# A third place for the even chunks' splits, and another order of the softmax steps in the ramp of a GNN and expert-FFN kernel

## The chip, the core and the metric

The kernel runs on one core of a Trainium2 chip. The metric is the device time of one execution in microseconds; the median of 3 runs before the change is 1020.13 us (1019.84 to 1020.68). Engine names are those of the profile: PE is the matrix engine, PEld its weight load, DVE the vector engine, ACT the scalar engine, POOL GpSimd, SP the engine that issues most transfers.

## What is computed

Two layers with a residual each, on x of 1354 rows by 256 (N = 128 experts, D = 256):

```python
x = x + _L0_gnn_ref(_layernorm(x), adj, ...)        # mask @ x / deg, two linear maps, relu
x = x + _L0_ffn_ref(_layernorm(x)[None], ...)[0]

def _L0_ffn_ref(x, positions, scales, value_weight, out_W, out_b):
    distances = jnp.linalg.norm(x[:, :, None, :] - positions[None, None, :, :], axis=-1)
    attn = jax.nn.softmax(scales / (distances + 0.1), axis=-1)
    out = jnp.einsum('btn,btd,nde->bte', attn, x, value_weight)
    return out @ out_W.T + out_b
```

Nearly all of the time is the einsum: each of 128 experts' 256x256 matrices is multiplied with all tokens, and the product is scaled by a token's weight for that expert and added up.

## The kernel before, in words

**Tiles, sets, chunks.** The 1354 tokens are 11 tiles of 128 (the last, tile 10, has 74). Tiles 0 to 2 are "plain". Tiles 3 to 10 form four pairs, `SETS`: set 0 is tiles 3 and 4, set 1 is 5 and 6, set 2 is 7 and 8, set 3 is 9 and 10. The experts go two at a time, 64 chunks. For one set and one chunk PE makes 7 block products in place of 8 (`PRODUCTS`, L58, Strassen's scheme in Winograd's form), each of them three matmuls of 256 columns, since every fp32 operand is split into a high and a low part: high x high, high x low, low x high (`set_products`, L1235 on). A plain tile takes 6 matmuls of 512 columns for each chunk (`plain_products`, L1223 on).

**Who does what for a chunk.** SP loads the experts into `v_raw[b]`, b = chunk mod 2. POOL makes the mixed blocks `v_mix` (`mix_experts`). ACT makes the high parts (`high_raw`, `high_mix`), POOL the low parts (`low_raw`, `low_mix`; the latter counts `v_made`). DVE reads each set's products out of PSUM in four instructions of 128x640, scaled by the attention weight, and adds them up (`add_first`, `add_second`; `set_half`, `set_rear`, `set_added`). ACT scales the plain products, POOL adds them. The four sets share PSUM in two halves, so set n waits for `set_added` of set n-2 at its start and for `set_rear` of set n-1 ahead of its seventh product. Even chunks' splits live in `v_hi0` and `v_lo0`, odd chunks' in the space of `w12` and `y_lo`, which is free once the first layer is done.

**The order around the change.** Every engine's program is written out by hand. The first layer's aggregation runs in a loop over tiles (`for s in range(TILES)`), and the second layer's preparation of tile s-1 or s-2 is threaded into it: normalization (`deviation`, `norm`), transposes (`turn_tile`), copies (`turned_tokens`), dot products with the positions (`cross_products`), on ACT square distances and square roots (`distances`), on DVE scales over distances and their maximum (`interactions`), on ACT the exponentials (`exponent`), on DVE the reciprocal of their sum (`invert_total`), on ACT the weights (`weights`, in the order of `WEIGHED`). POOL makes `z_norm` of each tile from DVE's `scale2`, and the mixed tokens (`mix_tokens`, `low_tokens`, which counts `pair_made`). The square root and the exponential need different tables of ACT, so ACT gathers exponentials into batches.

The **ramp** is the part after the aggregation in which chunks 0 and 1 are worked off in the order `RAMP` (set, chunk): (0,0), (1,0), (0,1), (1,1), (2,0), (3,0), (2,1), (3,1), numbered 0 to 7 below ("ramp set n"), since sets 2 and 3 get their tokens last. Ramp set 1 is issued in two pieces, because tile 8's dot products still lie in a bank that two of its products need. Behind the ramp a loop over pairs of chunks runs to the end. Lines that matter below: POOL L458 to L503, ACT L729 to L817, DVE L1030 to L1060, PE L1320 to L1344.

```python
                pool.wait_ge(scale2, s + 1)
                nc.gpsimd.tensor_scalar(z_norm[0:r, s:s + 1], mv[0:r, s, 1:2], rstd[0:r, s:s + 1], rstd[0:r, s:s + 1],
                                        ALU.mult, ALU.mult).then_inc(z_norm_made, 1)
...
                if s == LAST:
                    pool.wait_ge(v_hi_mix, 2)
                    low_mix(1)
```

Of the kernel before, what the change touches and what calls it, by code (L numbers as in the profile page):

```python
# [63 lines left out]
def gnn_ffn(nc, x, adj, W_self, b_self, W_nb, b_nb, W_comb, b_comb,  # L64
# [22 lines left out]
    with ctx:  # L87
# [270 lines left out]
        def _(pool):  # L358
# [44 lines left out]
            def low_raw(b, parts=1):  # L403
                for n in range(parts):
                    e = slice(n * PAIR // parts, (n + 1) * PAIR // parts)
                    nc.gpsimd.tensor_tensor(v_lo[b][:, 0:4, e].rearrange("p j n c -> p n j c"),  # L406
                                            v_raw[:, b, e].rearrange("p n (j c) -> p n j c", j=4),
                                            v_hi[b][:, 0:4, e].bitcast(F32).rearrange("p j n c -> p n j c"),
                                            ALU.subtract)

            def low_mix(b, parts=1):
                for n in range(parts):
                    at, hi = slice(n * 4 // parts, (n + 1) * 4 // parts), slice(4 + n * 4 // parts, 4 + (n + 1) * 4 // parts)
                    last = nc.gpsimd.tensor_tensor(v_lo[b][:, hi], v_mix[:, at], v_hi[b][:, hi].bitcast(F32), ALU.subtract)  # L414
                last.then_inc(v_made, 1)
# [36 lines left out]
            low_raw(0)  # L452
# [35 lines left out]
            for t in range(EARLY_RESIDUALS // 2):  # L488
                residual(t)
# [15 lines left out]
            with nc.Fori(1, CHUNKS // 2 - 1, engines=[mybir.EngineType.Pool]) as i:  # L505
                for b in range(2):
# [16 lines left out]
                    low_raw(1 - b)  # L523
# [15 lines left out]
            low_raw(1)  # L539
# [41 lines left out]
        def _(act):  # L581
# [147 lines left out]
            for s in range(TILES):  # L729
# [30 lines left out]
                elif s == 9:  # L760
# [7 lines left out]
                    for t in (3, 4):  # L768
                        exponent(t)
# [649 lines left out]
```

## Time and profile before

| | |
|---|---|
| median of 3 runs | 1020.13 us |
| the profiled execution's own time | 1018.67 us |
| its span, first to last instruction | 1016.9 us |
| PE busy | 1001.0 us (98%) |
| DVE busy | 906.6 us (89%) |
| POOL busy | 772.5 us (76%) |
| ACT busy | 358.1 us (35%) |
| mean granted clock of PE | 0.998 |

A busy time is the sum over an engine's instructions; the end of a matmul is modelled, so PE's share is high wherever matmuls follow each other. The profiled execution lies 1.46 us below the median. Times given as a moment (at 93.87) are microseconds from the start of the span.

### The profile page before, as it was taken

The numbers are of one execution on the slowest core, as the hardware profiler recorded it, in microseconds if no ns is written. First come the engines' busy times: TensorE is split into PE (matmuls) and PEld (weight loads), VectorE is DVE, ScalarE is ACT, GpSimd is POOL, SyncE is SP. The second block draws the span as 40 slices with busy tenths as digits, with TensorE's granted clock in tenths as the row PEclk, the third lists the DMA queues.
The fourth block names the chain that finished last, engine by engine and source line by source line (L and its number), as shares of the span: only waits on it lengthen the run. The fifth ranks groups of instructions, "written<-read, shape, count | busy, mean of one in ns | idle before, by whom it ended". The sixth has DMA issues, their size and how long they took to land.

```text
span 1016.9 us, 20546 instructions
## 1 busy us (share of the span) xinstructions
PE 1001.0 (98%) x7200; PEld 936.6 (92%) x7200; DVE 906.6 (89%) x1271; ACT 358.1 (35%) x756; POOL 772.5 (76%) x672
## 2 busy tenths in 40 slices
PE   8998999999999999999999999999999999999997
PEld 7897899999999999999999999999999999999996
DVE  5888899999999999999999999999999999999996
ACT  3668433333233332333323333233332333323322
POOL 3447788777787777877778777787777877778764
PEclk9999999999999999999999999999999999999999
DMA  7420011111110111111111111110111111111001
GB/s 248 165 66 22 22 41 41 22 40 41 41 41 23 39 41 41 41 24 38 41 41 41 23 39 41 41 41 26 36 41 41 41 25 37 41 41 41 21 1 56
DMA packets 23573, 45.66 MB, mean 45 GB/s; under 512 B 1830, under 2 KB 5306, under 8 KB 23556
## 3 DMA queue, kind: packets, MB, share of 16 engines
q1 hardware_dynamic: 22980, 44.39, 14.6%
q10 hardware_dynamic: 576, 1.05, 0.4%
q8 instruction: 10, 0.16, 0.1%
q14 instruction: 7, 0.06, 0.0%
HBM read 44.05 MB, written 1.39 MB: 45 GB/s over the span
## 4 chain that ended last, share of the span: by engine, by line
PE 91%; DVE 5%; ACT 2%; DMA 1%; issue 1%; SPq 0%; DVEq 0%; ACTq 0%
PE ps L1248 20%; PE ps L1249 20%; PE ps L1247 20%; PE ps L1229 9%; PE ps L1230 9%; PE ps L1228 9%; DMA b_cols<-in_L_gnn_b_nb_dram 1%; DVE attn L1006 1%; PE ps L1385 1%; PE ps L1186 1%; DVE normed L970 1%; PE ps L1188 1%; PE ps L1187 1%; DVE mask L941 1%; ACT attn L707 0%
## 5 line engine op out<-in xcount | busy, mean ns | idle before, releaser
L970 DVE SCALAR_TENSOR_TENSOR skip<-ps,attn_cur,skip 128x640 f32<-128x640 f32 x496 | 404.3, 878 | 38.1 <-PE ps L1249 38.1
L970 DVE SCALAR_TENSOR_TENSOR normed<-ps,attn_cur,normed 128x640 f32<-128x640 f32 x496 | 399.0, 875 | 37.7 <-PE ps L1249 37.7
L720 ACT ACTIVATE adj_sb<-ps,attn_cur 128x256 f32<-128x256 f32 x374 | 157.3, 472 | 599.1 <-PE ps L1230 589.8
L418 POOL TENSOR_TENSOR early<-early,adj_sb 128x512 f32<-128x512 f32 x189 | 233.6, 1236 | 163.3 <-ACT adj_sb L720 163.3
L1247 PE MATMUL ps<-v_hi,t_hi 128*128 128x256 f32 x896 | 252.5, 282 | 3.0 <-ACT attn L682 2.8
L1248 PE MATMUL ps<-y_lo,t_hi 128*128 128x256 f32 x896 | 253.1, 282 | 0.0
L1247 PE MATMUL ps<-w,t_hi 128*128 128x256 f32 x896 | 250.5, 280 | 1.2 <-DVE normed L970 0.5
L1248 PE MATMUL ps<-v_lo,t_hi 128*128 128x256 f32 x896 | 251.5, 281 | 0.0
L1249 PE MATMUL ps<-v_hi,t_lo 128*128 128x256 f32 x896 | 251.5, 281 | 0.0
L1249 PE MATMUL ps<-w,t_lo 128*128 128x256 f32 x896 | 251.4, 281 | 0.0
L1247 PEld LDWEIGHTS ps<-v_hi,t_hi 128*128 128x128 f32 x896 | 168.7, 188 | 9.5 <-ACT attn L682 3.0
L1247 PEld LDWEIGHTS ps<-w,t_hi 128*128 128x128 f32 x896 | 169.9, 190 | 8.0 <-POOL y_lo L414 0.9
L1248 PEld LDWEIGHTS ps<-v_lo,t_hi 128*128 128x128 f32 x896 | 168.8, 188 | 5.8
L1248 PEld LDWEIGHTS ps<-y_lo,t_hi 128*128 128x128 f32 x896 | 168.7, 188 | 5.7
L1249 PEld LDWEIGHTS ps<-v_hi,t_lo 128*128 128x128 f32 x896 | 168.9, 188 | 0.0
L1249 PEld LDWEIGHTS ps<-w,t_lo 128*128 128x128 f32 x896 | 168.5, 188 | 0.0
L406 POOL TENSOR_TENSOR y_lo<-v_raw,w 128x1024 fp32r<-128x1024 f32 x32 | 78.4, 2451 | 1.6 <-issue 1.6
L414 POOL TENSOR_TENSOR v_lo<-v_mix,v_hi 128x1024 fp32r<-128x1024 f32 x32 | 77.0, 2407 | 3.3 <-ACT v_hi L593 3.3
L406 POOL TENSOR_TENSOR v_lo<-v_raw,v_hi 128x1024 fp32r<-128x1024 f32 x32 | 77.0, 2405 | 3.3 <-ACT v_hi L589 3.3
L414 POOL TENSOR_TENSOR y_lo<-v_mix,w 128x1024 fp32r<-128x1024 f32 x32 | 78.8, 2462 | 0.0
L1230 PE MATMUL ps<-v_hi,t_lo 128*128 128x512 f32 x192 | 76.0, 396 | 0.0
L1229 PE MATMUL ps<-v_lo,t_hi 128*128 128x512 f32 x192 | 76.0, 396 | 0.0
(160 smaller groups left out, 1369.5 us busy)
## 6 DMA issues: line engine op xcount, KB each, us to landing
v_raw<-_L_ffn_value_weight_dram SPq DMA_DIRECT2D x64, 512.0 KB, 3.7
adj_sb<-in_adj_dram SPq DMA_DIRECT2D x10, 677.0 KB, 5.4
x_sb<-in_x_dram SPq DMA_DIRECT2D x2, 512.0 KB, 7.2
out_dram<-b_rep SPq DMA_DIRECT2D x6, 128.0 KB, 1.8
early<-in_L_gnn_W_comb_dram ACTq DMA_DIRECT2D x2, 256.0 KB, 7.3
adj_sb<-in_adj_dram SPq DMA_DIRECT2D x1, 391.4 KB
early<-in_L_gnn_W_self_dram ACTq DMA_DIRECT2D x1, 256.0 KB, 4.3
early<-in_L_gnn_W_nb_dram ACTq DMA_DIRECT2D x1, 256.0 KB, 5.8
```

The costliest lines, as they stand in the source:

```text
L406: nc.gpsimd.tensor_tensor(v_lo[b][:, 0:4, e].rearrange("p j n c -> p n j c"), v_raw[:, b, e].rearrange("p n (j c) -> p n j c", j=4), v_hi[ ...
L414: last = nc.gpsimd.tensor_tensor(v_lo[b][:, hi], v_mix[:, at], v_hi[b][:, hi].bitcast(F32), ALU.subtract)
L418: return nc.gpsimd.tensor_tensor(plain_acc[:, t], plain_acc[:, t], scaled[t], ALU.add)
L720: last = nc.scalar.activation(to[:, e].rearrange("p (j c) -> p j c", j=2), src[:, e], ACT.Copy, scale=cols(e))
L941: nc.vector.tensor_scalar(mask[0:r, i % 2, 0:T], adj_sb[0:r, i % ADJ_RING, :], 0.0, None, ALU.is_gt)\
L970: return nc.vector.scalar_tensor_tensor(a, five_at(q, h, e, r), scalar(r, t, e), a, ALU.mult, ALU.add)
L1228: nc.tensor.matmul(dst, hi, vh, start=(k == 0), stop=False)
L1229: nc.tensor.matmul(dst, hi, vl, start=False, stop=False)
L1230: last = nc.tensor.matmul(dst, lo, vh, start=False, stop=(k == K - 1))
L1247: nc.tensor.matmul(dst, hi, vh, start=True, stop=False)
L1248: nc.tensor.matmul(dst, hi, vl, start=False, stop=False)
L1249: last = nc.tensor.matmul(dst, lo, vh, start=False, stop=True)
```

## The change

It has four parts. **A third place:** chunk 0 keeps `v_hi0` and `v_lo0`, but every later even chunk gets its high parts in `y_hi` and its low parts in `maskT`, which the aggregation has done with; chunk 2's high parts then no longer wait for ramp set 5, and ACT and POOL make them ahead of the first plain products' scaling and of all 8 early residuals. **Squares within the batch:** `distances` is cut into `squares` and `roots`; the squares of tiles 8 and 9 go between exponentials, the roots stay behind the table load. **Tile 7's interactions** and ramp set 0's adding come on DVE in another order, interactions of tiles 9 and 10 go behind ramp set 2, and tile 10's transposes on PE go behind the first three products of ramp set 2, its dot products behind the sixth. **Plain products** of the ramp move one set later.

```diff
+        v_hi = [flat(y_hi)[:, 0:16 * P].rearrange("p (b n c) -> p b n c", b=8, n=PAIR), w12.rearrange("p s k (b n c) -> p (s k b) n c", n=PAIR, c=P),
+                v_hi0[:]]
+        v_lo = [maskT.rearrange("p s j c -> p (s j c)")[:, 0:16 * P].rearrange("p (b n c) -> p b n c", b=8, n=PAIR),
+                flat(y_lo)[:, 0:16 * P].rearrange("p (b n c) -> p b n c", b=8, n=PAIR), v_lo0[:]]
+        CHUNK_0 = 2
...
# POOL, behind the loop over tiles
             pool.wait_ge(inter, TILES)
-            for t in range(EARLY_RESIDUALS // 2):
-                residual(t)
-            low_tokens(SETS - 1)
             pool.wait_ge(v_in[0], 32)
             mix_experts(2)
-            for t in range(EARLY_RESIDUALS // 2, EARLY_RESIDUALS):
-                residual(t)
+            low_tokens(SETS - 1)
             pool.wait_ge(v_hi_raw, 3)
-            low_raw(0)
+            low_raw(0, 0)
             pool.wait_ge(v_hi_mix, 3)
             low_mix(0)
+            for t in range(EARLY_RESIDUALS):
+                residual(t)
...
# ACT, s == 9 of the loop over tiles
                     for t in (3, 4):
                         exponent(t)
+                    turned_tokens(9)
                     negate(5, 7)
-                    for t in (5, 6, 0):
-                        exponent(t)
-                    turned_tokens(9)
-                    exponent(1)
                     for t in (3, 4):
                         weights(t)
-                    exponent(2)
+                    squares(8)
+                    for t in (5, 6):
+                        exponent(t)
+                    squares(9)
+                    exponent(0)
+                    for t in (5, 6):
+                        weights(t)
                 else:
                     deviation()
-                    for t in (5, 6):
-                        weights(t)
-                    distances(8)
+                    roots(8)
+                    weights(0)
                     norm()
-            distances(9)
-            for t in (0, 1, 2):
-                weights(t)
+            roots(9)
             turned_tokens(LAST)
             high_mixed_tokens(SETS - 2)
             distances(10)
+            first_plain(0)
+            for t in (1, 2):
+                exponent(t)
             exponents(7, 9)
...
-            act.wait_ge(set_done, RAMP.index((3, 0)) + 1)
-            high_raw(0)
+            act.wait_ge(agg, TILES)
+            high_raw(0, 0)
...
# DVE, s == LAST of the loop over tiles, then behind it
-                    for t in (3, 4, 5, 6, 0, 1):
+                    for t in (3, 4):
                         invert_total(t)
+                    interactions(7)
                     dve.wait_ge(set_done, 2)
                     dve.wait_ge(attn_made, 2)
                     add_first(0, 0, ramp_weights(0), True)
-                    invert_total(2)
+                    for t in (5, 6):
+                        invert_total(t)
+                    add_second(0, 0, ramp_weights(0))
+                    invert_total(0)
...
-            add_second(0, 0, ramp_weights(0))
             dve.wait_ge(second_done, 1)
             ramp_set(1)
-            for t in range(8, TILES):
+            interactions(8)
+            ramp_set(2)
+            for t in (1, 2, 7, 8):
+                invert_total(t)
+            for t in (9, 10):
                 interactions(t)
-            for t in (7, 8):
-                invert_total(t)
-            ramp_set(2)
+            ramp_set(3)
...
# PE
             set_products(1, CHUNK_0, None, (4, 5)).then_inc(second_done, 1)
-            turn_tile(LAST)
             pe.wait_ge(v_made, 2)
             set_products(0, 1, 2, range(0, 3))
+            turn_tile(LAST)
+            set_products(0, 1, 2, range(3, 6))
             cross_products(LAST)
-            set_products(0, 1, 2, range(3, 6))
             pe.wait_ge(dist2, TILES)
             plain_products(0, CHUNK_0)
```

On ACT, from the first exponentials to the standard deviation of tile 10 (`std`, behind ACT's table load; L707 is an exponential, L713 a weight, L682 a square, L669 and L671 the copies of turned tokens, L697 the negation), before:

```order
L707 ACT_TABLE_LOAD
L707 ACTIVATE attn,total<-attn,neg_max 128x128 x2
L697 ACTIVATE neg_max<-peak 128x2
L707 ACTIVATE attn,total<-attn,neg_max 128x128 x3
L669 ACTIVATE early<-ps 128x256
L671 ACTIVATE t_hi<-ps 128x256
L707 ACTIVATE attn,total<-attn,neg_max 128x128
L713 ACTIVATE attn<-attn,total 128x128 x2
L707 ACTIVATE attn,total<-attn,neg_max 128x128
L734 ACT_TABLE_LOAD
L734 ACTIVATE std<-mv,eps 74x1
```

and now (lines are 4 higher or more: L711 exponential, L717 weight, L679 square, L666 and L668 the copies):

```order
L711 ACT_TABLE_LOAD
L711 ACTIVATE attn,total<-attn,neg_max 128x128 x2
L666 ACTIVATE early<-ps 128x256
L668 ACTIVATE t_hi<-ps 128x256
L701 ACTIVATE neg_max<-peak 128x2
L717 ACTIVATE attn<-attn,total 128x128 x2
L679 ACTIVATE attn<-ps,z_norm 128x128
L711 ACTIVATE attn,total<-attn,neg_max 128x128 x2
L679 ACTIVATE attn<-ps,z_norm 128x128
L711 ACTIVATE attn,total<-attn,neg_max 128x128
L717 ACTIVATE attn<-attn,total 128x128 x2
L738 ACT_TABLE_LOAD
```

Two exponentials have left this batch, two weights and two squares have come into it, and the copies of tile 9 stand earlier.

On POOL, behind the last `mix_tokens` (the four rows on `early`, the last of which stands first here), before and with the waits:

```order
L430 TENSOR_TENSOR early<-early 128x128 [waits pool_step]
L446 TENSOR_TENSOR x_sb<-x_sb,b_out_bc 128x256 [waits norm2,inter]
L446 TENSOR_TENSOR x_sb<-x_sb,b_out_bc 128x256 [waits norm2] x3
L435 TENSOR_TENSOR t_lo<-early,t_hi 128x512 [waits s_hi_made]
L398 TENSOR_TENSOR v_mix<-v_raw 128x256 [waits v_made,v_in0]
```

and now:

```order
L429 TENSOR_TENSOR early<-early 128x128 [waits pool_step]
L402 TENSOR_TENSOR v_mix<-v_raw 128x256 [waits v_made,v_in0,inter]
L403 TENSOR_TENSOR v_mix<-v_raw 128x256
L404 TENSOR_TENSOR v_mix<-v_raw,v_mix 128x256 [waits pool_step]
L405 TENSOR_TENSOR v_mix<-v_mix,v_raw 128x256 [waits pool_step]
L434 TENSOR_TENSOR t_lo<-early,t_hi 128x512 [waits s_hi_made]
```

The low parts of the fourth pair's mixed tokens (`t_lo`, the instruction that counts `pair_made` to 4) now stand behind the mixing of chunk 2, and both behind the wait for tile 10's interactions (`inter`).

On DVE, from the interactions of tile 9 (L1006 and L1007 are interactions, L999 reciprocals of sums, L970 adds; the first four adds are ramp set 2's, the last ramp set 3's), before:

```order
L1006 RECIPROCAL attn<-attn 128x128
L1007 ISA attn,peak<-attn,scales_bc 128x128
L1007 ISA peak 128x1
L1006 RECIPROCAL attn<-attn 74x128
L1007 ISA attn,peak<-attn,scales_bc 74x128
L1007 ISA peak 74x1
L999 RECIPROCAL total<-total 128x1 x2
L970 SCALAR_TENSOR_TENSOR skip<-ps,attn,skip 128x640 x4
L999 RECIPROCAL total<-total 128x1
L999 RECIPROCAL total<-total 74x1
L970 SCALAR_TENSOR_TENSOR skip<-ps,attn,skip 128x640 x4
```

and now, from ramp set 2's adds to ramp set 3's (L1014 and L1015 interactions, L1007 reciprocals, L978 adds):

```order
L978 SCALAR_TENSOR_TENSOR skip<-ps,attn,skip 128x640 x4
L1007 RECIPROCAL total<-total 128x1 x4
L1014 RECIPROCAL attn<-attn 128x128
L1015 ISA attn,peak<-attn,scales_bc 128x128
L1015 ISA peak 128x1
L1014 RECIPROCAL attn<-attn 74x128
L1015 ISA attn,peak<-attn,scales_bc 74x128
L1015 ISA peak 74x1
L978 SCALAR_TENSOR_TENSOR skip<-ps,attn,skip 128x640 x4
```

Ramp set 2's four adds stood behind the interactions of tiles 9 and 10 and now stand ahead of them.

## Rows read from the trace of the kernel before

**Rows 1.** Busy time by stretch, each with count, then granted clock, DMA share, GB/s
```profile
94.17:97.58 3.41, 2.93 (x14) 2.52 (x13) 3.03 (x4) 3.29 (x10) 3.17 (x3) 0.50 0.18 11
130.00:980.00 850.00, 850.00 (x6143) 801.08 (x6142) 776.49 (x964) 272.86 (x542) 683.05 (x544) 1.00 0.13 36
```

**Rows 2.** PE in order of time: start, us, what, idle time before and its releaser
```profile
90.07 0.33 PE L1201 MATMUL ps<-pos_norm,shares 64*128 64x128 f32 x1 [1.04 <-ACT t_hi L671]
...
93.87 0.38 PE L1247 MATMUL ps<-v_hi,t_hi 128*128 128x256 f32 x1 [2.83 <-ACT attn L682]
...
95.09 0.64 PE L1141 MATMUL ps<-ident,normed 128*128 128x128 f32 x2
96.21 0.58 PE L1247 MATMUL ps<-w,t_hi 128*128 128x256 f32 x1 [0.48 <-POOL y_lo L414]
...
99.85 0.39 PE L1228 MATMUL ps<-v_hi,t_hi 128*128 128x512 f32 x1
...
101.25 0.29 PE L1247 MATMUL ps<-w,t_hi 128*128 128x256 f32 x1
...
122.19 0.38 PE L1247 MATMUL ps<-w,t_hi 128*128 128x256 f32 x1 [0.51 <-DVE normed L970]
```

**Rows 3.** The chain that ended last, 119 to 126: start, us, what
```profile
122.92 2.48 DVE normed L970 x3
...
125.44 0.39 PE ps L1247
125.83 0.12 PE ps L1248
```

**Rows 4.** POOL in order of time
```profile
93.47 0.34 POOL L470 TENSOR_SCALAR z_norm<-mv,rstd 74x1 f32<-74x1 f32 x1 [1.53 <-DVE shift L1042]
93.77 2.38 POOL L414 TENSOR_TENSOR y_lo<-v_mix,w 128x1024 fp32r<-128x1024 f32 x1
...
102.93 2.83 POOL L446 TENSOR_TENSOR x_sb<-x_sb,b_out_bc 128x256 f32<-128x256 f32 x4 [1.62 <-DVE peak L1007]
106.80 1.30 POOL L435 TENSOR_TENSOR t_lo<-early,t_hi 128x512 fp32r<-128x512 f32 x1 [1.04 <-ACT t_hi L675]
108.05 0.76 POOL L398 TENSOR_TENSOR v_mix<-v_raw 128x256 f32<-128x256 f32 x1
```

**Rows 5.** ACT in order of time
```profile
87.21 0.40 ACT L707 ACTIVATE attn<-attn,neg_max 128x128 f32<-128x128 f32 x1
...
89.39 0.36 ACT L669 ACTIVATE early<-ps 128x256 f32<-128x256 f32 x1
...
90.31 0.68 ACT L713 ACTIVATE attn<-attn,total 128x128 f32<-128x128 f32 x2
...
91.39 1.28 ACT L734 ACT_TABLE_LOAD   x1
92.69 0.29 ACT L734 ACTIVATE std<-mv,eps 74x1 f32<-74x1 f32 x1
...
99.05 0.36 ACT L682 ACTIVATE attn<-ps,z_norm 74x128 f32<-74x128 f32 x1 [1.52 <-PE ps L1211]
...
102.80 0.82 ACT L720 ACTIVATE early<-ps,attn 128x256 f32<-128x256 f32 x2
```

**Rows 6.** DVE in order of time
```profile
87.92 0.19 DVE L1005 TENSOR_SCALAR attn<-attn 128x128 f32<-128x128 f32 x1
88.14 0.95 DVE L1006 RECIPROCAL attn<-attn 128x128 f32<-128x128 f32 x1
...
89.35 0.40 DVE L999 RECIPROCAL total<-total 128x1 f32<-128x1 f32 x5
...
91.08 1.68 DVE L969 TENSOR_SCALAR skip<-ps,attn 128x640 f32<-128x640 f32 x2 [0.48 <-ACT attn L713]
...
93.21 0.15 DVE L1042 SCALAR_TENSOR_TENSOR shift<-mv,rstd 74x1 f32<-74x1 f32 x1
...
103.00 3.26 DVE L970 SCALAR_TENSOR_TENSOR skip<-ps,attn,skip 128x640 f32<-128x640 f32 x4
```

More of the change, by code:

```diff
@@ L401, in mix_experts, with low_raw, low_mix @@
                 nc.gpsimd.tensor_tensor(v_mix[:, 3], v_mix[:, 1], raw_block(b, B21), ALU.subtract).then_inc(v_mixed, 1)
[L403 to L415, printed above, removed]
+            def low_raw(b, to):
+                nc.gpsimd.tensor_tensor(v_lo[to][:, 0:4].rearrange("p j n c -> p n j c"),
+                                        v_raw[:, b].rearrange("p n (j c) -> p n j c", j=4),
+                                        v_hi[to][:, 0:4].bitcast(F32).rearrange("p j n c -> p n j c"), ALU.subtract)
+            def low_mix(to):
+                nc.gpsimd.tensor_tensor(v_lo[to][:, 4:8], v_mix[:], v_hi[to][:, 4:8].bitcast(F32), ALU.subtract)\
+                  .then_inc(v_made, 1)
             def add_plain(t):
@@ L451, in _ @@
             pool.wait_ge(v_hi_raw, 1)
-            low_raw(0)
+            low_raw(0, CHUNK_0)
             pool.wait_ge(pos_hi_made, 1)
@@ L455, in _ @@
             pool.wait_ge(v_hi_mix, 1)
-            low_mix(0)
+            low_mix(CHUNK_0)
             pool.wait_ge(rest_in, 16 * REST_LOADS)
@@ L477, in _ @@
                     pool.wait_ge(v_hi_raw, 2)
-                    low_raw(1)
+                    low_raw(1, 1)
                 if s == LAST:
@@ L522, in _ @@
                     pool.wait_ge(v_hi_raw, i * 2 + (b + 2))
-                    low_raw(1 - b)
+                    low_raw(1 - b, 1 - b)
                     pool.wait_ge(v_hi_mix, i * 2 + (b + 2))
@@ L538, in _ @@
             pool.wait_ge(v_hi_raw, c + 2)
-            low_raw(1)
+            low_raw(1, 1)
             pool.wait_ge(v_hi_mix, c + 2)
@@ L676, in high_mixed_tokens, with squares @@
                                      ACT.Copy).then_inc(s_hi_made, 1)
-            def distances(t):
+            def squares(t):
                 r = rows(t)
@@ L683, in distances, with roots @@
                                      bias=z_norm[0:r, t:t + 1]).then_inc(dist2, 1)
+            def roots(t):
+                r = rows(t)
                 act.wait_ge(dist2, t + 1)
@@ L691, in distances @@
                     root.then_inc(dist, 1)
+            def distances(t):
+                squares(t)
+                roots(t)
             def negate(a, b):
@@ L790, in _ @@
             distances(10)
+            first_plain(0)
+            for t in (1, 2):
+                exponent(t)
             exponents(7, 9)
-            first_plain(0)
-            exponents(9, 10)
-            exponents(10, 11)
-            for t in (7, 8):
+            for t in (1, 2):
                 weights(t)
@@ L798, in _ @@
             high_mixed_tokens(SETS - 1)
+            for t in (7, 8):
+                weights(t)
+            exponents(9, 10)
+            exponents(10, 11)
+            first_plain(2)
             for t in (9, 10):
                 weights(t)
-            first_plain(2)
+            act.wait_ge(v_in[0], 32)
+            act.wait_ge(agg, TILES)
+            high_raw(0, 0)
+            act.wait_ge(v_mixed, 3)
+            high_mix(0)
             def current(b, at):
@@ L1047, in _ @@
                     make_mask(s + 4)
-            add_second(0, 0, ramp_weights(0))
             dve.wait_ge(second_done, 1)
             ramp_set(1)
-            for t in range(8, TILES):
+            interactions(8)
[3 more added lines that the diff above has]
+            for t in (9, 10):
                 interactions(t)
-            for t in (7, 8):
-                invert_total(t)
-            ramp_set(2)
+            ramp_set(3)
             for t in (9, 10):
                 invert_total(t)
-            for n in range(3, 8):
+            for n in range(4, 8):
                 ramp_set(n)
@@ L1260, in first_set @@
                 pe.wait_ge(weights_act, 7)
-                set_products(0, 0, None, range(0, 4))
+                set_products(0, CHUNK_0, None, range(0, 4))
                 pe.wait_ge(maskT_made, 2 * TILES)
-                set_products(0, 0, None, range(4, 7))
+                set_products(0, CHUNK_0, None, range(4, 7))
             pe.wait_ge(shares_made, 1)
@@ L1306, in _ @@
                     last.then_inc(weights_turned, 1)
+            split_at = (CHUNK_0, 1)
             def ramp_set(n, t=None, b=0):
```

44 lines of the change are left out of this document (18 added, 26 removed).

## The prediction, made before the changed kernel was timed

> **What bounds the kernel now.** I read the busy time by stretch first. From 130 to 980 PE is busy for all of 850 us at full clock [rows 1]: the loop over chunks is matmul after matmul, and nothing in the change alters it (same instructions, same waits, other addresses for the even chunks' splits). So only the ramp can move, and PE's order of time there shows what there is to win [rows 2]: 1.04 us ahead of tile 9's dot products, 2.83 us ahead of the second piece of ramp set 1 (PE waits for ACT's square of tile 8, L682), 0.48 us ahead of ramp set 2 (it waits for POOL's last low part of chunk 1, L414), 0.51 us at 122.19. The chain then shows who ends the ramp: DVE's adds of ramp set 7, the third of which releases ramp set 8's seventh product at 125.44 [rows 3]; from there PE doesn't stop again. This product, 125.44, is my mark: where it comes in the changed kernel, less 125.44, is the difference in time. The busy times also show PE's granted clock at the lower of its two levels, 1.2 of 2.4 GHz, from 94.17 to 97.58, right behind the long waits [rows 1].
>
> A measurement of this kernel can tell about 0.2%, 2.0 us, from no change.
>
> **The gain: squares within the batch.** The copies of tile 9 (two of 0.27 each, started at 89.39 [rows 5]) move ahead of three exponentials, of which one takes 0.40 [rows 5], and start at 88.00. Tile 9's dot products then follow the first five products of ramp set 1 at 88.9 without a wait, and the square of tile 8 comes at 89.3 instead of 93.5, so the second piece of ramp set 1 starts at about 89.75, not 93.87 [rows 2]: 4.1 us earlier. It is six matmuls, over at 90.6. That gain is worth nothing by itself, since ramp set 2 must come next, and it waits for `v_made` 2.
>
> **What releases ramp set 2.** POOL's `low_mix(1)` ran from 93.77 for 2.38 us and released PE at 96.21 [rows 2, 4]. It stands behind `z_norm` of tile 10, which waited 1.53 us for DVE's `shift` [rows 4], which (93.21 [rows 6]) waited for ACT's `std` (92.69), which stood behind a table load of 1.28 us (91.39 [rows 5]). None of this is cut by the change; the order on ACT ahead of the table load decides. Two exponentials leave that batch (-0.80), two weights come in at 0.29 each (+0.58, half of the pair's 0.68 less their overlap [rows 5]) and two squares at about 0.27 (+0.54; the row has 0.36 with its latency [rows 5]): +0.3. And ACT now waits once: the weight of tile 5 needs the reciprocal of its sum, which DVE does behind tile 7's interactions and ramp set 0's first adds. DVE: two reciprocals (0.28 until tile 4's sum is there), interactions from 88.20 for 1.43 (87.92 to 89.35 [rows 6]), adds from 89.63 for 1.59 (two in 1.68 with overlap [rows 6]), reciprocal over at 91.4. ACT is there at 91.05: +0.4. So table load at 92.1, `std` at 93.4, `shift` at 93.9, `z_norm` at 94.2, `low_mix(1)` from 94.5 to 96.9, **ramp set 2 at 96.92, 0.7 later than before**. PE idles from 90.6 to 96.9, 6.3 us in one piece.
>
> **Ramp set 2.** Tile 10's transposes stood ahead of it, in the wait (95.09, 0.64 [rows 2]); now they follow its first three products: +0.4. Its dot products were followed by nine matmuls, 1.1 us, that hid ACT's square of tile 10 (0.36 [rows 5]); now only the plain products follow, which wait for it: +0.75 (end of the dot products, 0.1 to ACT, 0.36, 0.05 back). At the clock as before, ramp set 2's plain products start at 101.2 (99.85 before) and its seventh product at 102.7 (101.25 [rows 2]); DVE can add from 103.3 and before it did from 103.00 [rows 6].
>
> **DVE and POOL behind it.** DVE used to fill the wait with the interactions of tiles 8, 9 and 10; now it has only tile 8's, stands idle from 99 to 103.3, adds ramp set 2 for 3.2 (103.00, four in 3.26 [rows 6]) and does tiles 9 and 10 then. Before them it needs the sum of tile 8: ACT scales plain tile 0 (from 102.9, 0.82 [rows 5]), loads the table (1.28), makes four exponentials and a negation (1.8): 106.9. Then two interactions of 1.2 (88.14 to 89.35 [rows 6]): ready at 109.4, where before POOL was released by them at 102.93 [rows 4]. Two things wait for that. DVE's adds of ramp set 3 run from 109.4, and PE's seventh product of ramp set 4, ready at 110.5, waits for the third of them (start + 2.5, by the row of 122.92 [rows 3]) until 111.9: +1.4. And POOL, whose wait for tile 10's interactions stands ahead of `mix_experts(2)` and that ahead of `low_tokens(3)`, mixes for four times 0.76 (from 109.5 to 112.6) and makes the low tokens in 1.30 [rows 4] until 113.9. Ramp set 5 is the first of the fourth pair and needs them: PE, done with ramp set 4 at 112.35, waits until 113.95: +1.6. From there nothing stops it: three times 21 matmuls of 256 columns at 0.12 [rows 3] and three times six plain ones at 1.40 together (99.85 to 101.25 [rows 2]) take it to ramp set 8 at 125.75; DVE gets ramp set 7 at 126.15, its third add ends 2.5 later, and the mark comes at 128.7, **3.2 us later than before**. The waits before of 0.5 at 122.19 and the like are gone in this sum already, since it counts moments, not waits.
>
> **The clock.** Before, PE paused 2.83 us and 1.04 shortly ahead, and 3.4 us at the lower level followed, in which 14 matmuls took 2.93, 0.21 each instead of 0.12 [rows 1, 3]. Now it pauses 6.3 us. At worst the lower level lasts from the restart at 96.9 for longer than those 3.4 us, say 5 (+1.9); at best it ends at 97.58 as before (0). I take the same 3.4 us from the restart, 2.7 more than before behind that moment, at (1 - 0.12/0.21): +1.1. Everything behind ramp set 2 follows from it, so this goes into the sum undiminished.
>
> The Trainium skill, page "TensorE: Matmul & The Clock Gate", section "Terms", prices such time as a half of it, since the gate passes 4 of 8 pulses: the same 2.7 us would cost 1.35 and the sum be 0.2 higher. It also says, under "What's actually happening", that the lower level is the default and activity lifts it, and that the number of slow matmuls differs between runs of the same kernel; no row here shows the latter.
>
> **The third place and the residuals** I cost at nothing. Chunk 2's high parts move from behind ramp set 5 to 113.4, where ACT has the weights of tiles 9 and 10 (after DVE's adds of ramp set 3) and POOL's mixes; POOL's two low parts (2.4 each [rows 4]) are done at 119.3, PE needs them at 125.75, so the cover is 6 us. Eight residuals (2.83 for four [rows 4]) then push POOL's first `add_plain` to 126.0 and with it ACT's scaling of plain tile 2 to 126.9. PE's next plain products, behind the mark at 128.7, need it: cover 1.8 us. If the stalls above did not happen, PE would be there at about 126, and this would cost up to 1 us in their place. The steady loop's POOL (683 busy in 850 [rows 1]) makes up the rest.
>
> **Sum:** 3.2 + 1.1 = 4.3 us. Against the profiled execution's 1018.67 this is 1023.0. The median of the runs lies 1.46 higher, at 1020.13, so the forecast is 1024.4.
>
> **Rivals.**
> - The clock doesn't cost more, or costs 1.9: 3.2 to 5.1 us, 1023.3 to 1025.2. With 1 us of error in my moments on either side, 1022.3 to 1026.2 is the forecast's own range. Chance 0.68.
> - No real difference. The stalls at ramp sets 4 and 5 don't form, because the interactions of tile 10 are done by 106 rather than 109.4. What PE has to do from 96.92 to the mark is 7 times 21 matmuls at 0.12 (17.6), 6 times 1.40 (8.4), 0.65 for dot products and 0.4 for transposes, 27.1 together; with 0.75 for the square and 0.7 for the clock as before it is there at 125.5, with 1.1 more for the clock at 126.6: 0 to +1.2, and with the residuals' 1 us up to +2. Against it: ACT's chain from the plain products to tile 8's sum has no slack in it. 1020 to 1022. Chance 0.18.
> - Faster. Ramp set 2's release is not bound to tile 10's `shift`: if that came by 92.2, when POOL's `low_raw(1)` ends, `low_mix(1)` would run until 94.6 and PE restart at 94.7 instead of 96.92. By the sum of the case before, 94.7 + 28.5 is 123.2: -2.2, 1017.9. For it speaks that PE is ready at 90.6 and DVE, too, starts 1.4 earlier; against it that `std` still stands behind a table load which itself stands behind more work. It decides at 92.2. Chance 0.14.
> - That the third place does nothing: in the sum it does nothing. At 122.19 PE waited for DVE, not for POOL's low parts [rows 2]; it would matter only in the faster case, and is part of it.
>
> **Numbers.** Slower by over 0.2% (2.0 us) 0.68, within it 0.18, faster 0.14. The range takes in the forecast's own range, the case without difference and the edge of the faster one: 1018.4 to 1026.4.
>
> **What would show it.** Right: PE idle in one piece of over 5 us ended by POOL's L413 at about 96.9; the last table load ahead of `std` near 92.1; DVE idle for some 4 us ahead of ramp set 2; ramp set 5 released by POOL's `t_lo` (L434) at about 114; the clock low behind 97.6. Wrong: ramp set 2 before 96, or no wait at ramp sets 4 and 5, or the loop's chunks (850 of 850 busy) taking another time than before.

## The result and the profile after

| | before | after |
|---|---|---|
| median of 4 runs, us | 1020.40 (1019.84 to 1020.78) | 1026.60 (1026.22 to 1026.77) |
| ratio, 95% interval | | 1.0066 (1.0055 to 1.0078) |
| profiled execution, its span | 1018.67, 1016.9 | 1026.22, 1024.4 |

The changed kernel is 6.2 us slower, against a forecast of 4.3. Its 1026.6 lies 0.2 us above the upper end of the range. The direction and the waits came as forecast; the clock's term did not.

**PE in order of time** (start, us, what, idle time before and its releaser):

```profile
88.77 0.32 PE L1214 MATMUL ps<-pos_norm,shares 64*128 64x128 f32 x1
...
89.55 0.39 PE L1260 MATMUL ps<-v_hi,t_hi 128*128 128x256 f32 x1
...
96.77 0.58 PE L1260 MATMUL ps<-w,t_hi 128*128 128x256 f32 x1 [6.25 <-POOL y_lo L413]
...
98.86 0.63 PE L1154 MATMUL ps<-ident,normed 128*128 128x128 f32 x2
...
103.08 0.50 PE L1241 MATMUL ps<-v_hi,t_hi 128*128 128x512 f32 x1 [0.51 <-ACT attn L679]
...
113.84 0.38 PE L1260 MATMUL ps<-v_hi,t_hi 128*128 128x256 f32 x1 [1.35 <-DVE skip L978]
114.07 0.28 PE L1261 MATMUL ps<-v_lo,t_hi 128*128 128x256 f32 x1
114.18 0.28 PE L1262 MATMUL ps<-v_hi,t_lo 128*128 128x256 f32 x1
115.85 0.53 PE L1260 MATMUL ps<-v_hi,t_hi 128*128 128x256 f32 x1 [1.39 <-POOL t_lo L434]
116.18 0.41 PE L1261 MATMUL ps<-v_lo,t_hi 128*128 128x256 f32 x1
116.39 0.41 PE L1262 MATMUL ps<-v_hi,t_lo 128*128 128x256 f32 x1
...
131.89 0.39 PE L1260 MATMUL ps<-y_hi,t_hi 128*128 128x256 f32 x1 [0.50 <-DVE normed L978]
```

The second piece of ramp set 1 starts at 89.55 and not at 93.87 [rows 2], and PE then stands still for 6.25 us in one piece. Ahead of ramp set 4's seventh product it waits for DVE, ahead of ramp set 5 for POOL's `t_lo`. The mark is at 131.89, 6.45 behind that of before [rows 3].

**Busy time by stretch** (PE, PEld, DVE, ACT, POOL, each with count; then PE's granted clock, DMA share, GB/s):

```profile
91.99:96.77 4.78, 0.00 (x0) 0.00 (x1) 4.08 (x9) 3.05 (x7) 2.85 (x4) 0.50 0.00 0
96.77:102.20 5.43, 5.43 (x24) 5.09 (x25) 1.97 (x5) 1.18 (x3) 2.58 (x3) 0.50 0.27 97
102.20:115.85 13.65, 10.39 (x66) 8.81 (x65) 10.36 (x22) 10.55 (x33) 5.92 (x10) 1.00 0.01 2
115.85:119.20 3.35, 3.35 (x16) 3.35 (x17) 2.02 (x3) 1.43 (x2) 2.79 (x2) 0.50 0.00 0
```

There are **two** stretches at the lower level. The first begins within the long pause, 4.8 us ahead of its end, and lasts for 5.43 us of work behind it, 10.2 us in all. The second begins with ramp set 5, right behind the two waits, and lasts 3.35 us: 0.21 us from matmul to matmul (116.18 to 116.39) where 114.07 to 114.18 had 0.11.

**POOL, ACT and DVE in order of time**, the rows that answer to [rows 4 to 6]:

```profile
94.01 0.34 POOL L469 TENSOR_SCALAR z_norm<-mv,rstd 74x1 f32<-74x1 f32 x1 [1.93 <-DVE shift L1054]
94.31 2.41 POOL L413 TENSOR_TENSOR y_lo<-v_mix,w 128x1024 fp32r<-128x1024 f32 x1
...
111.49 0.74 POOL L402 TENSOR_TENSOR v_mix<-v_raw 128x256 f32<-128x256 f32 x1 [7.18 <-DVE peak L1015]
...
114.49 1.26 POOL L434 TENSOR_TENSOR t_lo<-early,t_hi 128x512 fp32r<-128x512 f32 x1
```
```profile
91.22 0.70 ACT L717 ACTIVATE attn<-attn,total 128x128 f32<-128x128 f32 x2 [0.32 <-DVE total L1007]
91.94 1.28 ACT L738 ACT_TABLE_LOAD   x1
93.23 0.29 ACT L738 ACTIVATE std<-mv,eps 74x1 f32<-74x1 f32 x1
...
102.67 0.36 ACT L679 ACTIVATE attn<-ps,z_norm 74x128 f32<-74x128 f32 x1 [1.97 <-PE ps L1224]
```
```profile
105.21 3.26 DVE L978 SCALAR_TENSOR_TENSOR skip<-ps,attn,skip 128x640 f32<-128x640 f32 x4 [6.40 <-PE ps L1262]
...
108.95 0.93 DVE L1014 RECIPROCAL attn<-attn 128x128 f32<-128x128 f32 x1
...
111.33 3.25 DVE L978 SCALAR_TENSOR_TENSOR skip<-ps,attn,skip 128x640 f32<-128x640 f32 x4
...
129.37 3.26 DVE L978 SCALAR_TENSOR_TENSOR normed<-ps,attn,normed 74x640 f32<-74x640 f32 x4 [0.61 <-PE ps L1262]
```

POOL's row at 111.49 is the knot: four mixes and the low tokens stand behind DVE's interactions of tile 10, which stand behind DVE's adds of ramp set 2, for which DVE had waited 6.40 us.

From 140 to 980 PE is busy all the time in both kernels. The spans differ by 7.5 us, 1.05 more than the marks. That remainder lies in the loop: 58 chunks (between ACT's high parts that start at 152.71 and 971.25 before, at 159.18 and 978.75 after) take 818.5 us before and 819.6 after.

### The profile page after: what moved, and what is told of

It is laid out like the page before. It is cut to its first block, busy times and chain, and to the rows that moved or that the text cites. A ratio compares the mean times of both kernels' runs of the same rounds, so it can differ in the third digit from the quotient of the medians.

```text
span 1024.4 us, 20546 instructions
## 1 busy us (share of the span) xinstructions
PE 1004.8 (98%) x7200; PEld 940.6 (92%) x7200; DVE 906.5 (88%) x1271; ACT 358.2 (35%) x756; POOL 770.0 (75%) x672
## 3 DMA queue, kind: packets, MB, share of 16 engines
q10 hardware_dynamic: 576, 1.05, 0.4%
HBM read 44.05 MB, written 1.39 MB: 44 GB/s over the span
## 4 chain that ended last, share of the span: by engine, by line
PE 92%; DVE 4%; ACT 1%; POOL 1%; issue 0%; DMA 0%; DVEq 0%; ACTq 0%
PE ps L1261 21%; PE ps L1262 20%; PE ps L1260 20%; PE ps L1241 9%; PE ps L1242 9%; PE ps L1243 9%; DVE attn L1014 1%; PE ps L1398 1%; PE ps L1199 1%; PE ps L1201 1%; PE ps L1200 0%; DVE mask L949 0%; PE ps L1147 0%; PE ps L1291 0%; PE ps L1293 0%
## 5 line engine op out<-in xcount | busy, mean ns | idle before, releaser
L978 DVE SCALAR_TENSOR_TENSOR skip<-ps,attn_cur,skip 128x640 f32<-128x640 f32 x496 | 404.3, 879 | 38.2 <-PE ps L1262 38.2
L978 DVE SCALAR_TENSOR_TENSOR normed<-ps,attn_cur,normed 128x640 f32<-128x640 f32 x496 | 399.5, 875 | 38.6 <-PE ps L1262 38.6
L1261 PE MATMUL ps<-maskT,t_hi 128*128 128x256 f32 x868 | 244.6, 282 | 0.0
L1260 PE MATMUL ps<-y_hi,t_hi 128*128 128x256 f32 x868 | 243.9, 281 | 0.5 <-DVE normed L978 0.5
L1262 PE MATMUL ps<-y_hi,t_lo 128*128 128x256 f32 x868 | 244.4, 282 | 0.0
L1260 PEld LDWEIGHTS ps<-y_hi,t_hi 128*128 128x128 f32 x868 | 164.0, 189 | 6.2 <-DVE normed L978 0.7
L1261 PEld LDWEIGHTS ps<-maskT,t_hi 128*128 128x128 f32 x868 | 163.7, 189 | 5.3
L1262 PEld LDWEIGHTS ps<-y_hi,t_lo 128*128 128x128 f32 x868 | 164.2, 189 | 0.0
L1242 PE MATMUL ps<-y_lo,t_hi 128*128 128x512 f32 x192 | 76.1, 397 | 0.0
L1241 PE MATMUL ps<-w,t_hi 128*128 128x512 f32 x192 | 75.9, 395 | 0.0
L1243 PE MATMUL ps<-w,t_lo 128*128 128x512 f32 x192 | 75.8, 395 | 0.0
L408 POOL TENSOR_TENSOR maskT<-v_raw,y_hi 128x1024 fp32r<-128x1024 f32 x31 | 74.8, 2414 | 0.7 <-ACT y_hi L586 0.7
```

Source lines behind the costliest of these rows:

```text
L408: nc.gpsimd.tensor_tensor(v_lo[to][:, 0:4].rearrange("p j n c -> p n j c"), v_raw[:, b].rearrange("p n (j c) -> p n j c", j=4), v_hi[to][: ...
L978: return nc.vector.scalar_tensor_tensor(a, five_at(q, h, e, r), scalar(r, t, e), a, ALU.mult, ALU.add)
L1241: nc.tensor.matmul(dst, hi, vh, start=(k == 0), stop=False)
L1242: nc.tensor.matmul(dst, hi, vl, start=False, stop=False)
L1243: last = nc.tensor.matmul(dst, lo, vh, start=False, stop=(k == K - 1))
L1260: nc.tensor.matmul(dst, hi, vh, start=True, stop=False)
```

## The experiments

The theory: the loss is made of three things. DVE's adds of ramp set 2, put ahead of the interactions of tiles 9 and 10, delay those and with them two waits of PE; the long pause ahead of ramp set 2 and those waits lower the clock; and tile 10's steps on PE now lie on the path. The rivals: the third place (other addresses) slows the loop, or the waits are made up behind.

The twelve runs in one table. "Start to ramp" is, in the profiled execution, the time from DVE's first interactions (its custom instruction at 56.00 before) to its adds of ramp set 8 (126.10 before), less the same of before, 70.10; it leaves out how late a run's work starts and all that lies behind the ramp. The last column gives PE's waits between ramp set 2 and the mark over 0.6 us, and those just behind.

| kernel | median us | ratio to before (95%) | start to ramp | waits of PE |
|---|---|---|---|---|
| changed kernel | 1026.60 | 1.0066 (1.0055 to 1.0078) | +6.64 | 1.35, 1.39 |
| e1_third_place | 1020.95 | 1.0003 (0.9994 to 1.0012) | +2.13 | none |
| e2_inter_first | 1022.02 | 1.0020 (1.0010 to 1.0029) | +1.71 | 0.89 behind |
| e3_low_mix_first | 1023.54 | 1.0030 (1.0020 to 1.0040) | +2.06 | 1.37, 1.39 |
| e4_keep_clock | 1022.56 | 1.0027 (1.0017 to 1.0036) | +2.86 | 1.32 |
| e5_tile10_on_pe | 1024.61 | 1.0045 (1.0032 to 1.0058) | +5.11 | 1.34, 1.41 |
| e6_first_half | 1021.33 | 1.0011 (1.0003 to 1.0020) | +0.83 | 0.89 behind |
| e7_mended | 1020.66 | 1.0000 (0.9991 to 1.0009) | -0.90 | 0.89 behind |
| e8_mended_warm | 1020.16 | 0.9996 (0.9988 to 1.0005) | -1.08 | 1.05; 0.89 behind |
| e9_low_tokens_first | 1026.36 | 1.0059 (1.0044 to 1.0073) | +6.11 | 2.12 |
| e11_warm_second_only | 1025.65 | 1.0053 (1.0040 to 1.0066) | +5.02 | 1.31 |
| e13_mended_residuals | 1019.50 | 0.9993 (0.9984 to 1.0002) | -0.94 | none |
| e14_mended_residuals_warm | 1018.80 | 0.9986 (0.9976 to 0.9996) | -1.07 | 1.07 |

The kernel before had 1020.49 beside e1 to e4, 1021.03 beside e5 to e8 and 1020.19 beside the rest.

**e1: the third place alone, put into the kernel before** (`v_hi` and `v_lo` as in the diff of the change):

```diff
+        CHUNK_0 = 2
...
-            low_raw(0)
+            low_raw(0, to=CHUNK_0)
...
-            act.wait_ge(set_done, RAMP.index((3, 0)) + 1)
-            high_raw(0)
+            act.wait_ge(agg, TILES)
+            high_raw(0)
```

> The kernel before with the third place alone (even chunks from chunk 2 on in y_hi and maskT, high parts of chunk 2 no longer waiting for ramp set 5), every order as before. Theory A (all of the change's 6.2 us comes from the ramp's orders and the clock there): 1020.4, within 1 us of before; mark (seventh product of ramp set 8) at 125.4. Rival B (the other addresses make the loop slower, since 1.05 of the 7.5 us between the two spans lies behind the mark): 1021.4 or more, and 130 to 980 takes more time for the same chunks.

No difference, and 58 chunks take 818.6 us as before. The third place costs and gives nothing, and the addresses are no cause. But this run's trace shows something else:

```profile
92.80:102.70 9.90, 8.39 (x34) 7.46 (x35) 8.96 (x18) 7.24 (x22) 7.14 (x9) 0.50 0.20 54
```

In the same part of the program, behind the same pauses (1.04 and 2.83 us), the lower level lasted at least 9.90 us here, and 3.41 in the profiled execution of before [rows 1]. This execution took 1021.16 and that one 1018.67, while the medians differ by 0.5. The other executions of before say the same without a trace: of the 87 timed beside the experiments 3 had a mean granted clock of 0.998, like the profiled one, 51 had 0.996 or 0.997 and 33 had 0.994 or 0.995, like e1's. Beside e1 the two with 0.998 took 1017.3 and 1017.6, the eight with 0.994 took 1020.3 to 1021.7. So the length of a low stretch is no property of the kernel. It differs between executions, and the 3.4 us that the prediction took over was one draw, a short one.

**e2: interactions of tiles 9 and 10 ahead of ramp set 2's adds.**

```diff
+            for t in (9, 10):
+                interactions(t)
             ramp_set(2)
             for t in (1, 2, 7, 8):
                 invert_total(t)
-            for t in (9, 10):
-                interactions(t)
             ramp_set(3)
```

> The changed kernel with the interactions of tiles 9 and 10 again ahead of ramp set 2's adds on DVE. Theory A: PE's two waits ahead of ramp sets 4's seventh product (1.35) and 5 (1.39) go, and with them the second low stretch of the clock (1.5): 1026.6 - 4.2 = 1022.4. Rival C (the low stretch belongs to the first pause and comes anyway; only waits go): 1023.9. Rival D (DVE, which then adds ramp set 2 later, holds the later sets up instead): above 1025.

It gives back 4.6 us (1026.60 to 1022.02; by the ratios 4.7). DVE in its trace:

```profile
98.63 0.95 DVE L1014 RECIPROCAL attn<-attn 128x128 f32<-128x128 f32 x1
...
103.46 0.95 DVE L1014 RECIPROCAL attn<-attn 74x128 f32<-74x128 f32 x1 [3.55 <-ACT attn L689]
...
104.92 3.26 DVE L978 SCALAR_TENSOR_TENSOR skip<-ps,attn,skip 128x640 f32<-128x640 f32 x4 [0.18 <-PE ps L1262]
```

Tile 9's interactions fit into DVE's idle time, tile 10's are over at 104.74 and no longer at 111.4, and the adds start no later than they did. Both waits are gone, and so is the second low stretch (clock 1.00 from 102 on). Just behind the mark PE now waits 0.89 us (at 132.27), where the changed kernel has no wait; e7 below shows why. Of the parts undone singly, the order on DVE is the costliest.

**e3: `low_mix(1)` on POOL ahead of `z_norm` of tile 10.**

```diff
+                if s == LAST:
+                    pool.wait_ge(v_hi_mix, 2)
+                    low_mix(1)
                 pool.wait_ge(scale2, s + 1)
...
-                if s == LAST:
-                    pool.wait_ge(v_hi_mix, 2)
-                    low_mix(1)
```

> The changed kernel with POOL's low_mix(1) ahead of z_norm of tile 10, so that it doesn't wait for DVE's shift. Theory A (ramp set 2 is released by this alone, and all behind it moves along): low_mix(1) ends at 94.4, PE restarts at 94.5 instead of 96.8: 1026.6 - 2.3 = 1024.3, less up to 1 for a shorter low stretch. Rival D (DVE or ACT is late anyway): 1026 or more.

```profile
94.46 0.57 PE L1260 MATMUL ps<-w,t_hi 128*128 128x256 f32 x1 [3.96 <-POOL y_lo L413]
...
110.72 0.38 PE L1260 MATMUL ps<-v_hi,t_hi 128*128 128x256 f32 x1 [1.37 <-DVE skip L978]
...
112.73 0.36 PE L1260 MATMUL ps<-v_hi,t_hi 128*128 128x256 f32 x1 [1.39 <-POOL t_lo L434]
```

3.1 us come back by the medians, 3.7 by the ratios, where 2.3 to 3.3 were expected. PE restarts 2.3 us earlier, and the chain behind it moves along with it, both waits included: it was not the distance to other work that set them. The release of ramp set 2 by POOL is shown. This kernel's runs fall in two groups, three of 1020.8 to 1021.0 and nine of 1023.3 to 1024.7. The profiled one is of the first and has no second low stretch (clock 1.00 from 112.73 to 119) and a first one of only 3.4 us behind the restart. What the others looked like no trace shows, but their mean granted clock was 0.993 to 0.997, and that of the first three 0.998: the two groups differ by the clock.

**e4: the changed kernel with its clock kept up**, by 26 small matmuls in the pause ahead of ramp set 2 and 6 in that ahead of ramp set 5; nothing reads their results.

```diff
+            pe.wait_ge(dist2, LAST)
+            for _ in range(26):
+                nc.tensor.matmul(plain_bank[:, 0:P], ones[:], ones[:], start=True, stop=True)
             pe.wait_ge(v_made, 2)
...
             ramp_set(4, 2, 0)
+            pe.wait_ge(plain_scaled, 3)
+            for _ in range(6):
+                nc.tensor.matmul(plain_bank[:, 0:P], ones[:], ones[:], start=True, stop=True)
```

> The changed kernel with 26 matmuls on constants (results never read) in PE's pause ahead of ramp set 2 and 6 ahead of ramp set 5, nothing else touched. Theory A (of the change's 6.2 us, 1.9 are the first low stretch of the clock beyond 97.58 and 1.5 the second): clock full throughout, 1026.6 - 3.4 = 1023.2. Rival E (the clock costs only the 1.1 us of the prediction, the rest of the miss is waits): 1025.5.

```profile
88.00:130.00 42.00, 39.42 (x280) 35.75 (x279) 33.36 (x59) 23.84 (x66) 29.96 (x32) 1.00 0.09 26
```

With the clock full throughout, the wait of 1.32 us for DVE remains and 4.0 us go (by the ratios also 4.0). That is the price of the clock in the changed kernel. What stays over before is 2.8 us (1.7 to 3.7) by the ratio and 2.86 by the start to the ramp. That is near the forecast's sum without its clock term, 3.2, but the two are not quite the same thing: the 3.2 still hold the low clock of before, some 0.7, and e4 has none. Without it the forecast's sum would be 2.5.

**e11: only the 6 small matmuls ahead of ramp set 5.**

> The changed kernel with the 6 small matmuls alone, whose results are never read, in TensorE's pause ahead of ramp set 5. It splits the clock term. Theory A: the second stretch of low clock (17 matmuls at 0.21 us) is worth about 1.5 us and goes: 1026.6 - 1.5 = 1025.1, while the waits and the first low stretch stay. Rival: all of the clock's cost lies in the first stretch, and the time stays at 1026.6.

```profile
113.89:119.00 5.11, 5.05 (x37) 4.76 (x38) 4.03 (x7) 2.59 (x4) 4.47 (x4) 1.00 0.00 0
```

The second low stretch is gone, and the first ends at 102.2 as in the changed kernel. The gain is 1.0 us by the medians, 1.3 by the ratios (whose intervals overlap), 1.6 by the start to the ramp. So of the clock's 4.0 us about 1.3 are the second stretch and 2.7 the first.

**e5: tile 10's steps on PE at their old places.**

```diff
+            turn_tile(LAST)
             pe.wait_ge(v_made, 2)
             set_products(0, 1, 2, range(0, 3))
-            turn_tile(LAST)
-            set_products(0, 1, 2, range(3, 6))
             cross_products(LAST)
+            set_products(0, 1, 2, range(3, 6))
```

> The changed kernel with tile 10's transposes again ahead of the wait for v_made 2 and its dot products again behind the third product of ramp set 2. Theory A: the transposes (0.4 at full clock, 0.6 at the lower) and the wait for the square (0.5) leave ramp set 2, and since DVE's and POOL's later steps hang on it, all of it arrives at the end: 1026.6 - 1.1 = 1025.5. Rival D (the stalls at ramp sets 4 and 5 absorb it): 1026.6.

```profile
96.27 0.58 PE L1260 MATMUL ps<-w,t_hi 128*128 128x256 f32 x1 [1.45 <-POOL y_lo L413]
...
100.37 0.37 PE L1260 MATMUL ps<-w,t_hi 128*128 128x256 f32 x1
100.58 0.29 PE L1261 MATMUL ps<-y_lo,t_hi 128*128 128x256 f32 x1
...
101.17 0.39 PE L1241 MATMUL ps<-v_hi,t_hi 128*128 128x512 f32 x1
```

2.0 us come back, 0.9 more than expected (by the ratios 2.1, about 1 more). The wait for tile 10's square is gone. The transposes split the pause (4.06 and 1.45 us in place of 6.25). Both later waits (1.34, 1.41) and the second low stretch remain. In the trace the start to the ramp is 1.5 us shorter, nearly all of it between PE's restart and ramp set 2's plain products: 96.27 to 101.17 is 4.90 us, 96.77 to 103.08 in the changed kernel 6.31. The low clock ends about 4.3 us behind the restart (100.58, from where the matmuls take 0.29 and not 0.41) and not 5.43, which at (1 - 0.12/0.21) makes an estimated 0.5 us. That leaves about 1.0 for the steps themselves.

**e6: e2 and e5 together.**

> The changed kernel with both orders undone, PE's for tile 10 and DVE's interactions of tiles 9 and 10; what is left of the change is the third place, the squares in the batch and tile 7's interactions. Theory A: 0.6 for the later release of ramp set 2 and some 0.5 to 1.5 more of the low clock than before, nothing else: 1020.4 + 1.5 = 1021.9 at most and about 1 below the run with the interactions alone undone, 1021.0. Rival F (the earlier start on DVE makes it faster than before): below 1020.

As expected, about 1 us above before. **e7: e6 with `low_mix(1)` first as well.**

> The same with low_mix(1) ahead of z_norm of tile 10 as well, so that the gain of the squares in the batch can reach ramp set 2. Theory A: PE restarts at 94.5 to 94.9 (96.21 in the kernel before) after a pause of 3.9, and nothing waits long behind it: 1020.4 - 2.0 = 1018.4. Rival D (DVE bounds the ramp): 1020.

The expectation failed. Up to the ramp's end the kernel is 0.9 us ahead of before, but the time is the same. The trace shows where it goes, on ACT and PE in chunk 2:

```profile
123.87 0.84 ACT L724 ACTIVATE adj_sb<-ps,attn_cur 128x256 f32<-128x256 f32 x2 [5.28 <-POOL early L417]
124.60 1.06 ACT L586 ACTIVATE w<-v_raw 128x1024 fp32r<-128x1024 f32 x1
127.96 1.06 ACT L590 ACTIVATE w<-v_mix 128x1024 fp32r<-128x1024 f32 x1 [2.29 <-POOL v_mix L513]
128.93 0.82 ACT L724 ACTIVATE adj_sb<-ps,attn_cur 128x256 f32<-128x256 f32 x2
```
```profile
129.80 0.50 PE L1241 MATMUL ps<-y_hi,t_hi 128*128 128x512 f32 x1 [0.89 <-ACT adj_sb L724]
```

ACT waits for POOL's `add_plain` and mixes, which stand behind eight residuals in one run (116.98 to 122.55 on POOL), and PE then waits for ACT. This is the cover that the prediction named: it holds while the ramp is late, and is gone when it is not. The same 0.89 us stand in e2, e6 and e8. **e8: e7 with 15 small matmuls in the pause.**

> The same with 15 matmuls on constants (results never read) in what is left of PE's pause. Theory A: the low clock behind the pause goes, 0.5 to 1.5 less than the mended kernel: 1017.4. Rival (the mended kernel's pause of 3.9 costs no clock in most runs): no difference.

The clock is full, but PE now waits 1.05 us for DVE's adds at 104.89, and still 0.89 in chunk 2. The expected step beyond e7 did not come; the difference of the two ratios is 0.0004, within both intervals.

**e13: e7 with the residuals divided.**

```diff
             mix_experts(2)
+            for t in range(3):
+                residual(t)
             low_tokens(SETS - 1)
+            for t in range(3, EARLY_RESIDUALS):
+                residual(t)
...
             low_mix(0)
-            for t in range(EARLY_RESIDUALS):
-                residual(t)
```

> The kernel e7_mended with its 8 residuals on GpSimd no longer in one run: 3 behind mix_experts(2), 5 behind low_tokens(3). Theory A: the wait of 0.9 us of TensorE in the second chunk came from that run of 8, which delays ScalarE's scaling; it goes, and the time is about 1.2 below the kernel before, some 1019.4 where that has 1020.6. Rival: the wait has another cause (ScalarE's own work), and the time stays with the kernel before.

The wait of 0.89 is gone from the trace, which has none between 96 and the mark and none in chunk 2. The time is 0.7 below before by the ratio (interval down 1.6 to up 0.2), so the wait's cause is shown, the gain in time not. **e14: the same with 15 small matmuls.**

> The same with 15 small matmuls, whose results are never read, in TensorE's pause, so that its clock stays full. Theory A: a further 0.3 to 0.5 us, since VectorE's adds of ramp set 2 are what TensorE waits for next: about 1019.0 where the kernel before has 1020.6. Rival: VectorE absorbs all of it, no difference from e13.

1.4 us below before (0.4 to 2.4), the one version whose interval lies below it. In the trace it is at the end of the ramp only 0.13 us ahead of e13, since PE waits 1.07 us for DVE at 104.23: that speaks for the rival. Whether e14 differs from e13 these runs don't tell.

**e9: the changed kernel with `low_tokens(3)` on POOL ahead of `mix_experts(2)` and its wait.**

> The changed kernel with GpSimd's low parts of ramp set 5 (low_tokens(3)) written ahead of mix_experts(2), so that they no longer stand behind the wait for VectorE's interactions of tile 10. Theory A: the wait of TensorE of 1.39 us for t_lo (GpSimd, line 434) shrinks or goes, and with it the second stretch of low clock may go too (worth up to 1.5); 1026.6 - 1.4 = about 1025.2, down to 1023.7. Rival: another release, of the interactions themselves, ends at the same time and nothing changes: 1026.6.

Missed: 0.2 us (0.7 by the ratios, the intervals overlap). The wait for `t_lo` went, as expected, but DVE's release came 0.77 us later. Its custom instruction of tile 10's interactions shows why:

```profile
109.91 0.29 DVE L1015 CUSTOM_DVE_ANT_0 attn<-attn,scales_bc 128x128 f32<-128x128 f32 x1
...
111.11 1.06 DVE L1015 CUSTOM_DVE_ANT_0 attn<-attn,scales_bc 74x128 f32<-74x128 f32 x1
112.10 0.08 DVE L1015 DVE_READ_ACCUMULATOR2_ANT peak<- 74x1 f32 x1
112.10 3.25 DVE L978 SCALAR_TENSOR_TENSOR skip<-ps,attn,skip 128x640 f32<-128x640 f32 x4
```
```profile
110.73 1.29 POOL L434 TENSOR_TENSOR t_lo<-early,t_hi 128x512 fp32r<-128x512 f32 x1 [6.30 <-ACT t_hi L672]
```

It takes 1.06 us in place of 0.29 and ends at 112.17, just behind POOL's `t_lo` (112.02), which had started ahead of it. Two waits of 1.35 and 1.39 became two of 2.12 and 0.27, and the second low stretch stayed.

## Why the prediction missed, step by step

The moments of the forecast ("at the clock as before") beside those of the trace:

| | forecast | trace | difference |
|---|---|---|---|
| ramp set 2 | 96.92 | 96.77 | -0.15 |
| its plain products | 101.2 | 103.08 | +1.9 |
| DVE adds it from | 103.3 | 105.21 | +1.9 |
| interactions of tile 10 done | 109.4 | 111.4 | +2.0 |
| ramp set 4's seventh product | 111.9 | 113.84 | +1.9 |
| ramp set 5 | 113.95 | 115.85 | +1.9 |
| mark | 128.7 | 131.89 | +3.2 |

- **The second piece of ramp set 1** came at 89.55 (forecast 89.75) and was worth nothing, as said.
- **The release of ramp set 2** held in each link: table load 91.94 (92.1), `std` 93.23 (93.4), `z_norm` 94.01 (94.2), release 96.77 (96.92). The faster case needed `shift` by 92.2, and it came near 93.75; e3 shows what it would have been worth, a restart at 94.46.
- **Tile 10's steps on PE:** forecast +0.4 and +0.75, 1.15 together. e5 measured 2.0 by the medians and 1.5 in the trace, of which some 0.5 is a low stretch that ends sooner. The steps themselves come to about 1.0, near the forecast; the 0.5 between trace and medians stays open.
- **The two waits** were forecast at 1.4 and 1.6 and measured 1.35 and 1.39; e2 shows that the place of the interactions makes both. Its edit takes them ahead of four short reciprocals as well, which take 0.56 us (108.39 to 108.95).
- **The clock** is the step that failed. The forecast added 1.1 us, with 1.9 as the worst. It took one low stretch and the length that this had in the profiled execution of before, 3.4 us. The table shows both errors: 1.9 us at the plain products, of which some 1.7 are the stretch that lasted 5.43 us from the restart at 96.77 (2.3, less the 0.6 that before paid behind its own restart at 96.21); and 1.3 more between ramp set 5 and the mark, since there was a second one, which the forecast lacked altogether. By row 115.85:119.20 that one costs 3.35 x (1 - 0.12/0.21) = 1.4, and e11 measured 1.3. Together they are up to 3.2 us beyond the forecast's clock of before, where 1.1 stood. e4 measured 4.0 for all of the low clock, of which some 0.7 is what before paid in the forecast's reckoning. Most executions of before paid more than that, by their mean clock (see e1). The waits were in the sum; what a wait does to the clock was counted only for the largest of them.
- **The Trainium skill,** page "TensorE: Matmul & The Clock Gate", section "What's actually happening", says that the number of slow matmuls differs between runs of the same kernel. The prediction cited it and left it out of the sum. The traces agree: 14 of them in 3.41 us before [rows 1], 34 in 9.90 us in e1, which is another kernel with the same order there, behind the same pauses; and the mean clocks of before's own executions differ (see e1). A forecast from it would have let the stretch be longer than the one seen. Its half (section "Terms") in place of (1 - 0.12/0.21) changes the term by 0.2 us and was not the matter.
- **The third place and the residuals** cost nothing in the changed kernel (e1; no wait behind the mark). The cover of 1.8 us was real and limited: in e2, e6, e7 and e8 it ran out and PE waited 0.89 us, within the "up to 1 us" forecast.
- **The loop.** Forecast as unchanged; the traces of before and after differ by 1.0 us over 58 chunks. In e2, e3 and e4, which have the changed kernel's loop, the same chunks took 818.9 to 819.0 us, in e5 to e14 819.5 to 819.6, in e1 818.6. So some 0.2 to 0.5 of the 1.0 can be the change's own (e2 to e4 against e1 and before); the rest varies between executions or chips, and why is open.
- **From the profiled execution to the median.** That the mark moved by 6.45 us and the medians by 6.2 doesn't settle the sum: the traces' spans differ by 7.5. The profiled execution of before lay 1.7 us below the median of its four runs, 1020.40, and that of the changed kernel 0.4 below its own. The forecast added 1.46 for this to the changed kernel's time. Execution against execution it was 1023.0 against 1026.22, 3.2 us off, 2.1 of them at the mark and 1.0 in the loop; 1.1 of that was made up by the 1.46, which was luck.

## What to carry to other kernels

A wait of the matmul engine can cost more than itself: count what each one, the small ones that follow closely upon each other too, does to the clock behind it, and take the length of a low stretch from several executions, as one profile is one draw. Before work is put ahead of a step on a busy engine, see who stands behind that step: here 3.3 us of adds ahead of 2.4 us of interactions held up POOL and PE, and undoing that one swap gave back 4.6 of 6.2 us. And a cover found in a late schedule can be gone when the schedule is mended, as e7 shows.

## What was not expected of the hardware

- Two pauses of 1.35 and 1.39 us with three matmuls between them were followed by about 3.4 us at the lower level, in the changed kernel, e5 and e9 (2.12 and 0.27 us), but not in the profiled execution of e3 (1.37 and 1.39 us). Six small matmuls ahead of the second pause's end kept the clock at 1.00 (e11).
- DVE's custom instruction of the interactions (0.29 us in most rows) was stretched to 0.60 in e7 (99.68, beside POOL's additions; 0.59 or 0.60 also in e1, e5, e6, e8, e13 and e14), to 1.06 in e9 and to 1.31 in e3 (98.74, beside POOL's `t_lo` from 98.64 to 99.91). In e3, e7 and e9 it ended 0.14 to 0.15 us behind the instruction with two inputs that POOL had begun before it. The Trainium skill, page "SBUF — State Buffer", section "SBUF: two separate sides", describes a pair of ports that the two engines share, by an exclusive lock for the whole instruction; these traces agree with it, but no run here was made to test it.
